# Storing the attention's queries and keys to DRAM in the row order in which they are loaded

**Trace summary.** The page is one execution under the profiler, slowest core; times in us unless marked ns, Lnnn a source line. Parts: engine busy times, 40 slices in busy tenths (PEclk is TensorE's granted clock), DMA queues, the critical chain, the costliest instruction groups (busy, mean ns, idle before and its releaser), DMA issues. The chain is left out here.

```text
span 2555.2 us, 51802 instructions
## 1 busy us (share of the span) xinstructions
PE 1942.7 (76%) x16288; PEld 1608.1 (63%) x16289; DVE 1719.6 (67%) x4446; ACT 1047.1 (41%) x1657; POOL 1185.5 (46%) x2040
## 2 busy tenths in 40 slices
PE   2788988888889889888889889887529999992000
PEld 2677777777667677677767767775328888882000
DVE  2467767766667677677767667775338889984555
ACT  0134444443444344344434434444226666662222
POOL 1012444444344344344434434444628888884444
PEclk9899999999999999999999999996559999996555
DMA  4445555555555455555545545543156555554675
GB/s 138 135 123 137 149 150 141 153 136 151 137 148 145 134 141 154 140 143 146 144 128 156 147 129 154 142 112 91 54 171 193 188 179 190 186 182 174 262 274 213
DMA packets 198740, 394.24 MB, mean 154 GB/s; under 512 B 45264, under 2 KB 139088, under 8 KB 187856
## 3 DMA queue, kind: packets, MB, share of 16 engines
q1 hardware_dynamic: 161616, 333.93, 44.9%
q0 software_dynamic: 36864, 57.15, 7.4%
HBM read 250.10 MB, written 139.82 MB: 153 GB/s over the span
## 5 line engine op out<-in xcount | busy, mean ns | idle before, releaser
L647 PE MATMUL ps_tok<-w_tok,xk 128*98 128x192 f32 x3072 | 593.3, 338 | 78.0 <-DMA k_aug<-key_rows 44.7
L988 DVE TENSOR_REDUCE maxes<-ps_m 114x4 f32<-114x912 f32 x384 | 422.3, 1100 | 321.8 <-PE ps_m L698 321.5
L647 PEld LDWEIGHTS ps_tok<-w_tok,xk 128*98 128x98 f32 x3072 | 484.6, 168 | 124.0 <-issue 81.7
L547 ACT ACTIVATE probs<-ps_e 114x912 f32<-114x912 f32 x384 | 355.9, 927 | 363.9 <-PE ps_e L722 329.1
L471 POOL DMA_INDIRECT xs_d<-x2p,slot x256 | 293.5, 1147 | 72.4 <-issue 72.4
L1303 POOL DMA_INDIRECT o_d<-o_g,dest x256 | 262.6, 1026 | 71.2 <-issue 55.4
L698 PE MATMUL ps_m<-k_aug,q_aug 49*114 49x228 f32 x1536 | 154.1, 279 | 82.3 <-DMA k_aug<-aug_d 80.9
L400 POOL TENSOR_TENSOR var_eps<-mv,eps 114x2 f32<-114x2 f32 x64 | 12.5, 195 | 407.4 <-DVE mv L1029 407.4
L742 PE MATMUL ps_oy<-probs,v 114*32 114x228 f32 x3072 | 198.2, 378 | 1.2 <-DVE o_n L1007 0.6
L722 PE MATMUL ps_e<-q_aug,k_aug 50*114 50x228 f32 x1536 | 185.0, 320 | 17.8 <-issue 16.2
L722 PEld LDWEIGHTS ps_e<-q_aug,k_aug 50*114 50x114 f32 x1536 | 109.0, 179 | 101.8 <-issue 78.5
(11 more groups left out here) (237 smaller groups left out, 5047.1 us busy)
## 6 DMA issues: line engine op xcount, KB each, us to landing
xk<-in_x_k SPq DMA_DIRECT2D x64, 1176.0 KB, 5.4
aug_d<-qk_c SPq DMA_DIRECT2D x256, 171.0 KB, 3.3
xg<-xs_d SPq DMA_DIRECT2D x64, 544.0 KB
q_aug<-aug_d SPq DMA_DIRECT2D x128, 171.0 KB, 4.2
k_aug<-aug_d SPq DMA_DIRECT2D x128, 171.0 KB, 4.2
parts<-o_d SPq DMA_DIRECT2D x19, 1152.0 KB, 6.6
wd<-in_down_k SPq DMA_DIRECT2D x64, 257.0 KB
q_aug<-aug_d SPq DMA_DIRECT2D x128, 85.5 KB, 3.3
```

The lines of the kernel that those rows point to most:

```text
L547: nc.scalar.activation(probs[:, t, pp:pp + 2].rearrange("p a e n -> p e a n"), pair_scores(ps_e), ACT.Exp, scale=SCALE).then_inc(s["exp_do ...
L647: mm = pe.matmul(ps_tok[0:PT, t * E:(t + 1) * E], xk[b][:, k, t * PT:(t + 1) * PT], w_tok[:, k, :], start=(k == 0), stop=(k == KC + KH - 1))
L988: nc.vector.tensor_reduce(maxes[im.par][:, t, :, pp:pp + 2], pair_scores(ps_m), AX.X, ALU.max).then_inc(s["max_read"], 1)
```

**Starting point.**

| what | before |
|---|---|
| time, median of 3 runs | 2561.42 us (2558.0 to 2569.46) |
| time of the profiled execution, its span | 2557.03 us, 2555.2 us |
| PE busy | 1942.7 us, 76% |
| DVE busy | 1719.6 us, 67% |
| ACT busy | 1047.1 us, 41% |
| POOL busy | 1185.5 us, 46% |
| PE and clock granted, 900 to 1200 us | 263.27 us of 300, 0.99 |
| DMA | 394.24 MB, mean 154 GB/s |
| aug_d stores | 256, 171.0 KB each, 3.3 us to landing |
| q_aug and k_aug loads of 32 rows | 128 each, 171.0 KB, 4.2 us to landing |
| q_aug loads of 16 rows | 128, 85.5 KB, 3.3 us to landing |

**Reference program.**

```python
h = tokens(x)                      # 196 patches, each with four shifted copies, projected to 192, layer norm
h = concatenate([h, txt], axis=1)  # 228 tokens
h = h + attention(layernorm(h))    # 12 heads of 16, scores * SCALE, column 0 masked for rows 1.., softmax, Wproj
h = h + ffn(layernorm(h))          # router picks 2 of 8 experts, gelu MLP of 256, layer norm of the sum

# attention
q = (x @ Wq.T).reshape(b, n, h, d)
kv = (x @ Wkv.T).reshape(b, n, h, 2 * d)
attn = jnp.einsum('bnhd,bmhd->bhnm', q, k) * SCALE
attn = attn.at[..., 1:, 0].set(neg_inf)
attn = softmax(attn)
out = jnp.einsum('bhnm,bmhd->bnhd', attn, v).reshape(b, n, c) @ Wproj.T
```

**Patch.** aug_d gets 48 rows for each piece: high, high, low for queries and high, low, high for keys. The high part is stored twice, from a source broadcast over the two places. Each half is stored as its parts become ready, in eight stores for an image (for each half two of 171 KB and two of 85.5 KB) where there were four of 171 KB. The loads are then four of 48 rows, where there were eight of 16 and 32 rows. The stored bytes grow by half, the loaded bytes stay as they were.

```diff
-        Q_DMAS = 8
+        Q_DMAS = 4
...
-            def store_qk(im):
-
-                i, b = im.n, im.par
-                sp.wait_ge(s["qh_ready"], 2 * i + 2)
-                sp.wait_ge(s["ql_ready"], 2 * i + 2)
-
-
-                for t in range(4):
-                    sp.dma_start(aug_d[b, t].rearrange("(l d) p n -> (d p) l n", l=2),
-                                 qk_c[:, t].bitcast(F32)).then_inc(s["aug_stored"], 16)
+            def aug_rows(im, t):
+                return aug_d[im.par, t].rearrange("(l d) p n -> (d p) l n", l=3)
+
+            def store_high(im, half):
+                sp.wait_ge(s["qh_ready"], 2 * im.n + 1 + half)
+                for t in (2 * half, 2 * half + 1):
+                    twice = qk_c[:, t, half, :].bitcast(F32).unsqueeze(1).broadcast_to([96, 2, N])
+                    rows = aug_rows(im, t)
+                    sp.dma_start((rows[:, 0:2], rows[:, 0:3:2])[half], twice).then_inc(s["aug_stored"], 16)
+
+            def store_low(im, half):
+                sp.wait_ge(s["ql_ready"], 2 * im.n + 1 + half)
+                for t in (2 * half, 2 * half + 1):
+                    sp.dma_start(aug_rows(im, t)[:, 2 - half], qk_c[:, t, 1 - half, :].bitcast(F32)
+                                 ).then_inc(s["aug_stored"], 16)
...
-                stored, free = 64 * (im.n + 1), 6 * (im.n - 4) + 6
+                stored, free = 128 * (im.n + 1), 6 * (im.n - 4) + 6
                 sp.wait_ge(s["aug_stored"], stored)
                 at_least(sp, s["exp_scores"], free)
                 for e in range(2):
                     r = 64 * e
-                    sp.dma_start(q_aug[q][r:r + 16].bitcast(F32), aug_d[b, e, 0:16]).then_inc(q_in[b], 16)
-                    sp.dma_start(q_aug[q][r + 16:r + 48].bitcast(F32), aug_d[b, e]).then_inc(q_in[b], 16)
-                    sp.dma_start(k_aug[q][r:r + 16].bitcast(F32), aug_d[b, 2 + e, 16:32]).then_inc(q_in[b], 16)
-                    sp.dma_start(k_aug[q][r + 16:r + 48].bitcast(F32), aug_d[b, 2 + e]).then_inc(q_in[b], 16)
+                    sp.dma_start(q_aug[q][r:r + 48].bitcast(F32), aug_d[b, e]).then_inc(q_in[b], 16)
+                    sp.dma_start(k_aug[q][r:r + 48].bitcast(F32), aug_d[b, 2 + e]).then_inc(q_in[b], 16)
...
                 if at[2].live:
-                    store_qk(at[2])
+                    store_high(at[2], 0)
+                    store_low(at[2], 0)
+                    store_high(at[2], 1)
+                    store_low(at[2], 1)
                     load_qk(at[2])
...
-                    at_least(act, s["aug_stored"], 64 * i)
+                    at_least(act, s["aug_stored"], 128 * i)
```

More of the change, by code:

```diff
@@ L1655, in early_fusion @@
     B = x_k.shape[0]
-    aug_d = nc.dram_tensor("aug_d", (2, 4, 32, PAIRS, N), F32, kind="Internal").ap()
+    aug_d = nc.dram_tensor("aug_d", (2, 4, 48, PAIRS, N), F32, kind="Internal").ap()
     h1_d = nc.dram_tensor("h1_d", (B, N, E), F32, kind="Internal").ap()
```

**Effect.** The edit cost 3.2% of the run time.

The kernel became slower: 2646.19 us median (2623.94 to 2657.08, 4 runs) against 2559.71 us (2551.61 to 2569.46, 4 runs), a ratio of the means of 1.0325 with a 95% interval of 1.0249 to 1.0402. The profiled execution has a span of 2642.4 us, 87.2 us more than the 2555.2 us of before.

A forecast was written before the change was run, and what follows sets the result against it. The prediction took TensorE as the attention stage's limit, with 80.9 us of waits for the pieces. Removing 55 to 75 us of wait, less 15 us returned at later waits, left about 48 us: 2513 us, range 2480 to 2556.

The forecast's parts named there:

- What bounds the kernel there: Attention stage: TensorE is busy nearly always; an image's first max_scores matmuls wait for key and query loads, 80.9 us in all.
- Four loads instead of eight: Loads of the pieces: issue takes 2.1 us less of 4.19 us an image, with 1.5 us counted as gain.
- Early stores of the first half: Stores to aug_d: half go out before the second half is ready, taking 0.5 us off the last store's issue.
- The larger stores: Stores to aug_d: half as many bytes again cost 1 us or so, some of it before the second half is ready.
- The conversion from wait to time: First score matmuls: pieces 1 to 1.5 us earlier an image remove 55 to 75 us of wait, counted as kernel time.
- 15 us given back at the wait for o_n: TensorE's next waits, such as 63.6 us for o_n from VectorE: 15 us of the gain comes back there.
- The way to the other side: Larger burst sharing queues with the image load lands 2 to 3 us later; about 2600 us; chance of slower 0.09.

**Why the prediction was wrong.**

The prediction said faster, 2513 us within 2480 to 2556. The measured time is 2646.19 us, against 2559.71 us before. The prediction had the pieces of queries and keys arrive 1 to 1.5 us earlier in each image: 1.5 us for fewer loads and 0.5 us for early stores, less 1 us or so for the larger stores. The runs show nothing for the loads, 0.8 us for the early stores, and 1.3 us lost to the copy. Eight stores and four loads in place of four and eight took another 0.3 us, a term that the prediction lacked and that isn't clear of noise in the kernel's time. In sum the loads go out 0.8 us later (6.78 against 5.98 us from the subtraction that ends the keys to the first load), which is what the wait shows: 49.8 us more over 64 images.

**Main cause.** The changed kernel is slower because it writes the high part of queries and keys to DRAM twice. That makes 24576 more packets in the kernel (223316 against 198740) and 22.4 MB more (416.65 against 394.24), 342 KB for an image. SyncE issues the loads only when all stores have landed, so this stands in the path of the first score matmuls. With the changed kernel's order and loads but the high part stored once (the third part of the rows then held values put there at the start), the kernel took 2546.27 us, 0.987 of before (0.982 to 0.992); with the copy it is at 1.033 (1.025 to 1.040). The copy puts 1.3 us (6.78 against 5.48) between the last part of the keys and the first load, in the mean of the images. Bytes and packets grow together here, and no run tells them apart.

**What bounds the kernel there: right.** The first score matmuls of each image wait for the pieces, and the time followed that wait: 51.4 us with only the early stores, 68.0 with the high part stored once, 80.9 before, 130.7 after, and 230.8 with the four old stores and four more of 85.5 KB, all late.

**Four loads instead of eight, 1.5 us gained an image: wrong, and the step that turned the sum.** The issue did shrink, from 3.8 to 1.7 us in the mean. But each load is larger and lands later, 5.3 and 5.9 us after its issue where the 32-row loads took 4.2. The last of the loads had landed 8.1 us after the first was issued before, and 8.3 us in the changed kernel (means of the images from 150 to 1750 us). With the four loads alone the kernel took 2580.33 us against 2580.31, a ratio of 1.000 (0.997 to 1.003). The prediction had argued that the bytes stay the same and had still counted most of the issue time; it should have asked whether issue or transfer ended last. Without this term its own other terms make the pieces 0.5 us late and not early. The Trainium skill (DMA: Bandwidth & Descriptors, Rules for kernel authors) advises to merge many small transfers into a large one, since under 64 KB one pays mostly overhead. These loads, of 85.5 and 171 KB, lie above that size, and merging them gained nothing, so the trace doesn't contradict it.

**Early stores of the first half, 0.5 us gained: right in direction, too small.** Alone they brought the time from ready to the first load from 5.98 to 5.16 us and the kernel to 0.984 of before (0.980 to 0.988), so they were worth 0.8 us an image and 42 us of the kernel (2538.20 against 2580.31). The changed kernel keeps this gain; with its eight stores all late it ran at 1.074.

**The larger stores, 1 us or so, partly hidden: mis-sized in what it does to the kernel.** They cost 1.3 us an image up to the first load, which is near the estimate. But the prediction set it against 2 us of gains, of which 0.8 us was real. It counted only the DMA engines' time and left out SyncE's: with the copy the issues of the eight stores took 5.65 us in the mean of the images, without it 4.31 us, so the copy also holds up the issue.

**The conversion from wait to time: incomplete.** The prediction counted a microsecond of wait as a microsecond. But with the longer waits TensorE's granted clock was lower too: 0.98 before and 0.95 after over 1400 us of the attention stage, with 4 us stretches at 0.50 (1.2 GHz) among them, where 1.00 is 2.4 GHz. Of the 87.2 us by which the span grew, 49.8 us are wait at these matmuls, and TensorE's busy time grew by 42.6 us for the same matmuls. The two go together at the ends of the series too: wait and busy time were 230.8 and 2048.9 us with half as many bytes again stored late, and 51.4 and 1934.6 us with the early stores alone. That the waits cause the lower clock is read from the order in the trace, where the half rate comes with pauses, and wasn't tested with the clock by itself.

**15 us given back at the wait for o_n: wrong place.** That wait was 63.6 us before and 63.5 us after, where the pieces came later, and it was 63.6 us too with the early stores alone, where they came earlier. In that run another wait grew, TensorE's for o_l from VectorE, from 5.6 to 19.0 us, against 29.5 us less at the score matmuls.

**The way to the other side.** The prediction named it, about 2600 us by a larger burst that lands later and loads that don't make it up. The outcome is of this kind: the wait grew by 0.8 us an image where it had 1 us, and the kernel ended 46 us above that figure. Its steps did not all come true. The first load went out 0.8 us later and not 2 to 3 us, and the early stores beside the image load were a gain by themselves, though the image load then landed in 6.1 us instead of 5.4.

**What to carry to other kernels.**

When an image's loads wait for its stores through DRAM, count what the stores add to that path before making them do work that the loads did. Here storing the high part twice cost 4.6% of the time before (1.033 against 0.987), and the merged loads that it allowed gained nothing. Split stores by the moment at which their data are ready, which by itself was worth 1.6% here. Merging the loads shortened their issue by 2 us an image, and that was worth nothing because the larger loads landed later.

**What was not expected of the hardware.**

- Issuing a DMA isn't a constant on SyncE. A store to aug_d took 0.45 us in the median before and 0.59 us for the high parts in the changed kernel, but single ones took up to 2.1 us before and 2.8 us after. Four additional stores of 14.25 KB, issued after the four of the kernel before, put 2.9 us (5.17 against 2.29 us, from the end of the subtraction for the keys) on the time until the last was issued, more than the 1.8 us of four at 0.45 us. What holds them up wasn't isolated.
- In that run the first load follows the last store's issue sooner, 2.23 us against 3.69 us, presumably since the large stores had a head start; from the end of the subtraction to the first load the four small ones added 1.4 us (7.40 against 5.98).
- In the stage from 300 to 1700 us the DMA share was 0.58 at 146 GB/s with the high part stored once, and 0.53 at 143 GB/s before, so the busy share rose more than the bytes moved, and alone it doesn't tell them.
